# Four bias passes in a row ahead of eight fp32 passes, instead of one ahead of each pair

## Chip, core and metric

The kernel runs on one core of a Trainium2 chip. The metric is device time in microseconds (us) of one execution; three runs of the kernel before gave a median of 1156.69 us (1154.6 to 1160.1). The profile is of one further execution, which took 1157.85 us; its span, from the first to the last instruction, is 1156.1 us.

## What is computed

128 graphs of 64 nodes with 128 features each, 8192 tokens in all, go through two layers. Each layer is a graph step and a mixture-of-experts feed-forward step, with a residual sum around each:

```python
x = x + graph_attention(layernorm(x), adj)              # layer 0
x = x + shared_ffn(layernorm(x)) + routed(layernorm(x)) # top 2 of 8 experts, hidden 512
x = x + gated_graph_convolution(layernorm(x), adj)      # layer 1
x = x + routed(layernorm(x))                            # top 2 of 8 experts, hidden 256

# an expert (and the shared network alike):
h = gelu(x @ W1 + b1)
y = h @ W2 + b2
```

The change touches the last line alone: how `b2` (for the shared network `b2s`) comes into the sum.

## The kernel before, in words

The tokens are cut into 16 blocks of 512. A block goes through graph part A (attention) and later through graph part C (convolution), each cut into some ten named operations. The program is laid out in 40 beats: beats 0 to 15 start A of blocks 0 to 15, beats 16 to 31 start C of them, and eight more follow. Tables of numbers (`PE_AT`, `DVE_AT` and so on) say in which of ten slots of which beat an operation stands; the generator `order` turns them into one fixed instruction order for each engine, and semaphores join the engines. Between the operations of A and C stand the feed-forward **units**, spread over the slots of each beat.

A unit is 512 rows. There are 16 shared units ("S", one for each block, beats 2 to 17) and 80 routed units ("F"): for each of the two layers and four groups of four blocks, ten units of four tiles of 128 rows, each tile with one expert. GpSimd (POOL) scatters normalised tokens to their slots in HBM by indirect DMAs (`scatter`, L580), the DMA queue of SyncE loads them transposed into `xs_t` (L489), the unit runs, its result goes to HBM (`ys`, L541), and POOL gathers it back (`gather`, L595).

A unit consists of steps, one for each 128 hidden features: 4 for S and for F of layer 0, 2 for F of layer 1. `up_product` (L1111) makes the first product of a step in PSUM tile `ps_h` in fp16, three passes for each tile (high and low halves, L1149 to L1151), after one pass that writes the bias `b1` of all four tiles (L1142). ScalarE (ACT) applies gelu into the fp32 tile `h32`. `down_product` (L1159), two steps behind, adds the step's share of the second product to the PSUM tile `ps_y`: four fp32 products of 128 by 128 by 128, one for each column block `c` of 128 (L1176 for S, L1189 for F). Each fp32 product shows in the trace as two LDWEIGHTS and two MATMUL rows; a MATMUL row is called a pass here.

In the **first** step of a unit each column block also gets its bias: a small fp16 product whose stationary operand has 40 rows (the biases of all experts in the rows of `brow`, twice, high and low halves, picked by `is_of` or `one_of`), L1174 for S and L1186 for F. It is issued just ahead of the fp32 product of the same column block. Only the very first of them has `start=True`, which clears the bank's written marks; each other one lands on columns that nothing of this unit has written. An F product reads its expert's weights at an address in registers, which TensorE's sequencer works out just before it (the rows "ISA").

When the last step is done, ACT copies `ps_y` out (L699, F) or VectorE (DVE) adds it to `X` (L1032, S). There are two `ps_y` tiles, so a unit's first step waits for the reader of the unit two before it (`y_free`).

Of the kernel before, what the change touches and what calls it, by code (L numbers as in the profile page):

```python
# [13 lines left out]
P = 128  # L14
D = 128
C = 4
# [7 lines left out]
T = 128  # L24
UNIT = 512
TPU = UNIT // T
# [32 lines left out]
def mk_adj_ffn_kernel(  # L59
# [153 lines left out]
    with ExitStack() as ctx:  # L213
        def sb(name, shape, dt=F32):
            return ctx.enter_context(nc.sbuf_tensor(name, shape, dt))
# [56 lines left out]
        BR = HALF + E  # L272
        B1 = (0, K0 * P)
        B2 = (B1[1] + K1 * P, B1[1] + K1 * P + D)
        BT, B2S = B2[1] + D, B2[1] + 2 * D
        BROWS = B2S + D
        brow = sb("brow", [BR, BROWS], F16)
        brow_f = ysb[0:BR].rearrange("p a b -> p (a b)")[:, 0:BROWS]
        one_of = sb("one_of", [BR, 2, P], F16)
# [58 lines left out]
        is_of = sb("is_of", [P, NR, 2, TILES_MAX], F16)  # L338
# [46 lines left out]
        def route_no(layer, g):  # L385
            return layer * NG + g
# [656 lines left out]
        def _(pe):  # L1043
# [110 lines left out]
            def y_free(n):  # L1154
                if n >= 2:
                    done = y_add if units[n - 2][0] == "S" else y_out
                    pe.wait_ge(done, KIND_NO[n - 2] + 1)

            def down_product(q):  # L1159
                n, k = STEP[q]  # L1160
                u = units[n]
                y = ps_y[n % 2]
                first, last = q == FIRST[n], q == LAST[n]
                pe.wait_ge(gelu, q + 1)
                if first:
                    y_free(n)
                    if n == 0:
                        pe.wait_ge(w2s_in, 16)
                        pe.wait_ge(setup_dve, 11)
                if u[0] == "S":  # L1170
                    for c in range(C):
                        o = y[:, c * D:(c + 1) * D]
                        if first:
                            pe.matmul(o, one_of[:, 1, :], brow[:, B2S:B2S + D], start=c == 0, stop=False,  # L1174
                                      skip_group_check=True)
                        ins = pe.matmul(o, h32[q % 4][:, c * P:(c + 1) * P], w2s[:, k, :], start=False,  # L1176
                                        stop=last, skip_group_check=True)
                else:
                    _, layer, g, m = u
                    r = route_no(layer, g)  # L1180
                    for c in range(C):
                        o = y[:, c * D:(c + 1) * D]
                        i = c * P // T
                        if first:
                            tile = m * TPU + i
                            pe.matmul(o, is_of[0:BR, r, 1, tile:tile + 1].to_broadcast([BR, P]),  # L1186
                                      brow[:, B2[layer]:B2[layer] + D], start=c == 0, stop=False, skip_group_check=True)
                        w = w2[layer][:, bass.ds(experts[n][i], 1), k, :].rearrange("p e d -> p (e d)")
                        ins = pe.matmul(o, h32[q % 4][:, c * P:(c + 1) * P], w, start=False, stop=last,  # L1189
                                        skip_group_check=True)  # L1190
                ins.then_inc(down, 1)
# [3 lines left out]
            for name, b in order(PE_AT):  # L1195
# [14 lines left out]
                if name == "wh":  # L1210
                    for c in range(C):
                        ins = pe.matmul(s0[:, c * D:(c + 1) * D], xt_a[:, c * P:(c + 1) * P], gat_w[:],
                                        start=True, stop=True)
# [42 lines left out]
                if name == "down":  # L1256
                    down_product(b)
# [22 lines left out]
```

## Time and profile before

| | |
|---|---|
| three runs | 1156.69 us median, 1154.6 to 1160.1 |
| profiled execution | 1157.85 us |
| its span | 1156.1 us |
| TensorE, pass busy time | 945.7 us (82%) |
| TensorE, weight loads | 731.3 us (63%) |
| VectorE | 500.1 us (43%) |
| ScalarE | 413.5 us (36%) |
| GpSimd | 588.4 us (51%) |
| mean granted TensorE clock | 0.894 of 2.4 GHz |

PE stands for TensorE's matmul passes, PEld for its weight loads, POOL for GpSimd, SP for SyncE. Passes are pipelined, so that a row's duration is a latency; what a pass costs in a stream is the distance from its start to the start of the next. In the rows, "128*128" after a tile name is the stationary operand's shape in the array, "40*128" one of 40 rows.

### The profile page before, as it was taken

The numbers are of one execution on the slowest core, as the hardware profiler recorded it, in microseconds if no ns is written. First come the engines' busy times: TensorE is split into PE (matmuls) and PEld (weight loads), VectorE is DVE, ScalarE is ACT, GpSimd is POOL, SyncE is SP. The second block draws the span as 40 slices with busy tenths as digits, with TensorE's granted clock in tenths as the row PEclk, the third lists the DMA queues.
The fourth block names the chain that finished last, engine by engine and source line by source line (L and its number), as shares of the span: only waits on it lengthen the run. The fifth ranks groups of instructions, "written<-read, shape, count | busy, mean of one in ns | idle before, by whom it ended". The sixth has DMA issues, their size and how long they took to land.

```text
span 1156.1 us, 23443 instructions
## 1 busy us (share of the span) xinstructions
PE 945.7 (82%) x8032; PEld 731.3 (63%) x8032; DVE 500.1 (43%) x1885; ACT 413.5 (36%) x642; POOL 588.4 (51%) x611
## 2 busy tenths in 40 slices
PE   5586878999999999999999999799599707937920
PEld 4465656777777777777777777576477505725710
DVE  5777677343353432634446443274248331300101
ACT  2453353443444433444444443244144312312300
POOL 2112663423034643467633676447663776477755
PEclk9997888999999999999999999798589866977965
DMA  8623343223322235354434443365445324626642
GB/s 233 165 65 85 93 112 64 62 57 79 72 60 59 71 81 97 79 101 102 116 79 98 98 108 74 79 133 124 114 109 122 101 69 104 153 89 126 136 129 70
DMA packets 248751, 114.62 MB, mean 99 GB/s; under 512 B 163450, under 2 KB 239284, under 8 KB 248644
## 3 DMA queue, kind: packets, MB, share of 16 engines
q1 hardware_dynamic: 232260, 79.54, 31.2%
q0 software_dynamic: 16384, 33.59, 10.2%
q8 instruction: 75, 1.23, 0.4%
q14 instruction: 32, 0.26, 0.1%
HBM read 32.33 MB, written 47.19 MB: 69 GB/s over the span
## 4 chain that ended last, share of the span: by engine, by line
PE 61%; POOL 14%; DVE 10%; issue 7%; DMA 5%; SPq 3%; ACT 0%; POOLq 0%; ACTq 0%
PE ps_y L1189 19%; POOL xs L580 8%; PE ps_h L1149 6%; PE ps_h L1142 6%; POOL gy L595 5%; PE ps_y L1176 5%; PE ps_h L1151 4%; PE ps_h L1150 4%; PE ps_y L1186 3%; DMA xt_f<-xhl 3%; DMA xs_t<-xs 1%; PE ps_s L1246 1%; PE ps_s L1078 1%; PE ps_s L1224 1%; PE ps_s L1046 1%
## 5 line engine op out<-in xcount | busy, mean ns | idle before, releaser
L580 POOL DMA_INDIRECT xs<-xhl,slot_u x256 | 258.1, 1008 | 124.4 <-issue 73.4
L595 POOL DMA_INDIRECT gy<-ys,slot_u x256 | 247.5, 967 | 99.9 <-issue 73.7
L694 ACT ACTIVATE h<-ps_h 128x512 f32<-128x512 f32 x240 | 141.7, 597 | 422.4 <-PE ps_h L1151 420.4
L1189 PE MATMUL ps_y<-w2p,h 128*128 x1280 | 208.9, 292 | 0.0
L1189 PEld LDWEIGHTS ps_y<-w2p,h 128*128 128x128 f32 x1280 | 164.5, 191 | 12.4
L1142 PE MATMUL ps_h<-is_of,brow 40*128 40x512 f16 x240 | 96.6, 403 | 84.1 <-DMA xs_t<-xs 75.7
L1189 PE MATMUL ps_y<-w,h 128*128 x640 | 131.0, 322 | 0.0
L1149 PE MATMUL ps_h<-xs_t,w1p_h 128*128 128x128 f16 x640 | 117.2, 222 | 0.0
L1151 PE MATMUL ps_h<-xs_t,w1p_l 128*128 128x128 f16 x640 | 115.5, 219 | 0.0
L1150 PE MATMUL ps_h<-xs_t,w1p_h 128*128 128x128 f16 x640 | 115.5, 219 | 0.0
L1189 PEld LDWEIGHTS ps_y<-w,h 128*128 128x128 f32 x640 | 93.6, 205 | 11.5
L1142 PEld LDWEIGHTS ps_h<-is_of,brow 40*128 40x128 f16 x240 | 22.4, 93 | 113.0 <-issue 88.3
L1176 PE MATMUL ps_y<-w2s,h 128*128 128x128 f32 x512 | 89.1, 306 | 0.0
L1149 PEld LDWEIGHTS ps_h<-xs_t,w1p_h 128*128 x640 | 62.3, 97 | 36.6 <-issue 36.6
L1176 PEld LDWEIGHTS ps_y<-w2s,h 128*128 128x128 f32 x512 | 75.2, 208 | 10.7 <-issue 2.2
L570 POOL TENSOR_TENSOR rs_f<-var_f,neg_half 128x4 f32<-128x4 f32 x16 | 16.8, 1049 | 117.2 <-DVE var_f L748 117.2
L1186 PE MATMUL ps_y<-brow,is_of 40*128 40x128 f16 x320 | 73.7, 230 | 0.3 <-ACT h L694 0.3
L1038 DVE TENSOR_TENSOR X<-X,gy 128x512 f32<-128x512 f32 x16 | 11.1, 694 | 133.3 <-DMA gy<-ys,slot_u 133.3
L1149 PE MATMUL ps_h<-xs_t,w_h 128*128 128x128 f16 x320 | 67.2, 240 | 0.0
L1151 PE MATMUL ps_h<-xs_t,w_l 128*128 128x128 f16 x320 | 67.1, 240 | 0.0
L1150 PE MATMUL ps_h<-xs_t,w_h 128*128 128x128 f16 x320 | 67.1, 239 | 0.0
L691 ACT ACTIVATE h<-ps_h,cols 128x512 f32<-128x512 f32 x64 | 43.9, 686 | 56.9 <-PE ps_h L1125 55.6
(197 smaller groups left out, 1745.6 us busy)
## 6 DMA issues: line engine op xcount, KB each, us to landing
ys<-ysb SPq DMA_DIRECT2D x80, 256.0 KB
xs<-adj_b SPq DMA_DIRECT2D x2, 2560.0 KB, 16.2
X<-in_x SPq DMA_DIRECT2D x16, 256.0 KB, 3.3
xs<-xhl,slot_u POOLq DMA_INDIRECT x256
gy<-ys,slot_u POOLq DMA_INDIRECT x256
result<-X SPq DMA_DIRECT2D x16, 256.0 KB
adj_a<-in_adj SPq DMA_DIRECT2D x16, 128.0 KB, 3.0
gy<-in_L_ffn_W1p SPq DMA_DIRECT2D x8, 256.0 KB, 4.0
```

Source lines behind the costliest of these rows:

```text
L570: pool.tensor_tensor(ln.rs[:], ln.var[:], neg_half[:, 0:C], ALU.pow).then_inc(ln.rstd, 1)
L580: pool.indirect_dma_start(xs_d[r % 2], bass.IndirectOffsetOnAxis(ap=slot_u[:, r, k, j:j + 1], axis=0), xhl[:, r % 2, j, :], None).then_inc ...
L595: pool.indirect_dma_start(gy[:, n % 2, k, c, :], None, ys_d[layer, GROUP_OF[b]], bass.IndirectOffsetOnAxis(ap=slot_u[:, r, k, c0 + c:c0 + ...
L691: act.activation(h32[b % 4][:], ps_h[b % 2][:], ACT.Gelu, bias=cols[:, k:k + 1], scale=1.0 / WSCALE).then_inc(gelu, 1)
L694: act.activation(h32[b % 4][:], ps_h[b % 2][:], ACT.Gelu, scale=1.0 / WSCALE).then_inc(gelu, 1)
L1142: pe.matmul(h[:], brow[:, B1[layer] + k * P:B1[layer] + (k + 1) * P], chosen, start=True, stop=False, skip_group_check=True)
L1149: pe.matmul(h[:, t], wh, xs[:, 0, t], start=False, stop=False, skip_group_check=True)
L1150: pe.matmul(h[:, t], wh, xs[:, 1, t], start=False, stop=False, skip_group_check=True)
L1151: ins = pe.matmul(h[:, t], wl, xs[:, 0, t], start=False, stop=i == TPU - 1, skip_group_check=True)
L1176: ins = pe.matmul(o, h32[q % 4][:, c * P:(c + 1) * P], w2s[:, k, :], start=False, stop=last, skip_group_check=True)
L1186: pe.matmul(o, is_of[0:BR, r, 1, tile:tile + 1].to_broadcast([BR, P]), brow[:, B2[layer]:B2[layer] + D], start=c == 0, stop=False, skip_gr ...
L1189: ins = pe.matmul(o, h32[q % 4][:, c * P:(c + 1) * P], w, start=False, stop=last, skip_group_check=True)
```

## The change

In the first step of a unit the four bias passes are issued together, ahead of the four fp32 products. Nothing is added or left out: the same 384 bias passes (4 in each of 96 units) with the same operands, and `start=True` still only on the first.

```diff
                 if u[0] == "S":
+                    for c in range(C if first else 0):
+                        pe.matmul(y[:, c * D:(c + 1) * D], one_of[:, 1, :], brow[:, B2S:B2S + D], start=c == 0, stop=False,
+                                  skip_group_check=True)
                     for c in range(C):
                         o = y[:, c * D:(c + 1) * D]
-                        if first:
-                            pe.matmul(o, one_of[:, 1, :], brow[:, B2S:B2S + D], start=c == 0, stop=False,
-                                      skip_group_check=True)
                         ins = pe.matmul(o, h32[q % 4][:, c * P:(c + 1) * P], w2s[:, k, :], start=False,
                                         stop=last, skip_group_check=True)
                 else:
                     _, layer, g, m = u
                     r = route_no(layer, g)
+                    for c in range(C if first else 0):
+                        tile = m * TPU + c * P // T
+                        pe.matmul(y[:, c * D:(c + 1) * D], is_of[0:BR, r, 1, tile:tile + 1].to_broadcast([BR, P]),
+                                  brow[:, B2[layer]:B2[layer] + D], start=c == 0, stop=False, skip_group_check=True)
                     for c in range(C):
                         o = y[:, c * D:(c + 1) * D]
                         i = c * P // T
-                        if first:
-                            tile = m * TPU + i
-                            pe.matmul(o, is_of[0:BR, r, 1, tile:tile + 1].to_broadcast([BR, P]),
-                                      brow[:, B2[layer]:B2[layer] + D], start=c == 0, stop=False, skip_group_check=True)
                         w = w2[layer][:, bass.ds(experts[n][i], 1), k, :].rearrange("p e d -> p (e d)")
                         ins = pe.matmul(o, h32[q % 4][:, c * P:(c + 1) * P], w, start=False, stop=last,
                                         skip_group_check=True)
```

On TensorE, the first step of a routed unit of layer 0, behind the last pass of the first product (L1151; "ISA" is the working out of an expert's address, and the bias line is L1186 before and L1183 after):

```order
 L1151 MATMUL ps_h<-xs_t,w1p_l 128x128
-L1186 MATMUL ps_y<-brow,is_of 128x128
-L1189 ISA
-L1189 MATMUL ps_y<-w2p,h_0 128x128
-L1186 MATMUL ps_y<-brow,is_of 128x128
-L1189 ISA
-L1189 MATMUL ps_y<-w2p,h_0 128x128
+L1183 MATMUL ps_y<-brow,is_of 128x128 x4
+L1189 ISA
+L1189 MATMUL ps_y<-w2p,h_0 128x128
+L1189 ISA
+L1189 MATMUL ps_y<-w2p,h_0 128x128
```

Before, bias and fp32 product alternate four times; after, one run of four bias passes is followed by one run of four fp32 products with their address rows.

The same place of a shared unit, on TensorE (L1174 before is L1172 after):

```order
 L1125 MATMUL ps_h<-xt_f,w1s_h 128x512
-L1174 MATMUL ps_y<-brow,one_of 128x128
-L1176 MATMUL ps_y<-w2s,h_0 128x128
-L1174 MATMUL ps_y<-brow,one_of 128x128
-L1176 MATMUL ps_y<-w2s,h_0 128x128
-L1174 MATMUL ps_y<-brow,one_of 128x128
-L1176 MATMUL ps_y<-w2s,h_0 128x128
-L1174 MATMUL ps_y<-brow,one_of 128x128
-L1176 MATMUL ps_y<-w2s,h_0 128x128
+L1172 MATMUL ps_y<-brow,one_of 128x128 x4
+L1176 MATMUL ps_y<-w2s,h_0 128x128 x4
```

What stands before and behind is as it was. The instruction orders of VectorE, ScalarE, GpSimd and SyncE are the same in both kernels.

## Rows read from the trace of the kernel before

**Rows 1.** The page: busy time of each engine

```profile
PE 945.7 (82%) x8032; PEld 731.3 (63%) x8032; DVE 500.1 (43%) x1885; ACT 413.5 (36%) x642; POOL 588.4 (51%) x611
```

**Rows 2.** Chain of waits: shares of 200 to 725 us, then of 1043 to 1106 us

```profile
by line: PE ps_y L1189 32.7%; PE ps_h L1149 9.7%; PE ps_h L1142 9.5%; PE ps_h L1151 6.6%; PE ps_h L1150 6.6%; PE ps_y L1176 6.5%; PE ps_y L1186 4.7%; PE ps_s L1246 2.3%; PE ps_s L1078 2.2%; PE ps_s L1046 1.7%; PE ps_s L1081 1.3%; PE ps_s L1
...
by line: PE ps_y L1189 41.5%; PE ps_h L1149 11.5%; PE ps_h L1142 11.2%; PE ps_y L1186 10.2%; PE ps_h L1151 8.1%; PE ps_h L1150 8.0%; DMA xs_t<-xs 7.7%; ACT ysb L699 1.0%; issue 0.9%
```

**Rows 3.** Windows: PE, PEld, DVE, ACT, POOL busy; clock; DMA share, GB/s

```profile
440.00:725.00 285.00, 275.64 (x2658) 218.42 (x2657) 135.54 (x509) 120.88 (x190) 157.29 (x156) 0.98 0.43 94
725.00:833.00 108.00, 85.51 (x698) 65.39 (x696) 46.98 (x178) 35.61 (x55) 64.59 (x65) 0.78 0.49 111
```

**Rows 4.** Timeline of TensorE: first step of a routed unit at 301 us

```profile
301.12 0.22 PE L1150 MATMUL ps_h<-xs_t,w1p_h 128*128 128x128 f16 x1
301.12 0.10 PEld L1151 LDWEIGHTS ps_h<-xs_t,w1p_l 128*128 x1
301.18 0.22 PE L1151 MATMUL ps_h<-xs_t,w1p_l 128*128 128x128 f16 x1
301.32 0.09 PEld L1186 LDWEIGHTS ps_y<-brow,is_of 40*128 40x128 f16 x1
301.33 0.23 PE L1186 MATMUL ps_y<-brow,is_of 40*128 40x128 f16 x1
...
303.22 0.49 PE L1189 MATMUL ps_y<-w2p,h 128*128 x2
303.64 0.39 PE L1142 MATMUL ps_h<-is_of,brow 40*128 40x512 f16 x1
303.96 0.23 PE L1149 MATMUL ps_h<-xs_t,w1p_h 128*128 128x128 f16 x1
304.02 0.22 PE L1150 MATMUL ps_h<-xs_t,w1p_h 128*128 128x128 f16 x1
```

**Rows 5.** Timeline of TensorE: end of a shared unit's first step

```profile
456.39 0.49 PE L1176 MATMUL ps_y<-w2s,h 128*128 128x128 f32 x2
456.71 0.38 PE L1123 MATMUL ps_h<-xt_f,w1s_h 128*128 128x512 f16 x1
456.93 0.38 PE L1124 MATMUL ps_h<-xt_f,w1s_l 128*128 128x512 f16 x1
```

**Rows 6.** Chain of waits: runs of 24 and of 8 fp32 passes, start, us

```profile
478.74 2.73 PE ps_y L1189 x24
...
850.69 0.95 PE ps_y L1189 x8
...
646.61 1.80 PE ps_s L1246 x8
```

**Rows 7.** Windows of L1186 alone (passes, loads, clock), 200 us on

```profile
200.00:725.00 525.00, 36.33 (x160) 14.85 (x160) 0.99 0.37 83
833.00:886.00 53.00, 5.45 (x24) 2.23 (x24) 0.88 0.51 111
955.00:996.70 41.70, 4.83 (x20) 1.90 (x20) 0.75 0.59 127
1043.00:1106.00 63.00, 9.13 (x40) 3.72 (x40) 0.91 0.60 130
```

**Rows 8.** Windows of L1174 alone, the bias passes of shared units

```profile
0.00:200.00 200.00, 8.14 (x36) 3.32 (x36) 0.90 0.44 117
200.00:725.00 525.00, 6.33 (x28) 2.58 (x28) 0.99 0.37 83
```

**Rows 9.** Timeline of POOL: start, us, instruction [idle before, what ended it]

```profile
644.59 1.06 POOL L570 TENSOR_TENSOR rs_g<-var_g,neg_half 128x4 f32<-128x4 f32 x1 [4.13 <-DVE var_g L748]
...
672.32 1.06 POOL L570 TENSOR_TENSOR rs_g<-var_g,neg_half 128x4 f32<-128x4 f32 x1 [1.38 <-DVE var_g L748]
...
888.38 1.07 POOL L595 DMA_INDIRECT gy<-ys,slot_u  x1 [12.87 <-DVE X L1040]
...
1109.25 0.94 POOL L595 DMA_INDIRECT gy<-ys,slot_u  x1 [7.36 <-DMA ys<-ysb]
```

## The prediction

> **What bounds the kernel now.** First the busy times of the page: TensorE is busy for 82% of the span, the next engine, POOL, for 51% [rows 1]. That is an average over unlike stretches, so I went on to the chain of waits. From 200 to 725 us it consists almost wholly of TensorE's lines, and so it does in the last stretch of units, 1043 to 1106 us [rows 2]. In between, and after 1106 us, POOL's indirect DMAs take over for whole stretches. TensorE also sets two shorter pieces: the units from 833 us on, for whose stored results POOL stands idle 12.87 us until 888.38 [rows 9] (the row names a VectorE instruction as releaser; the gather there is the first of a group, which by the program waits for the last unit's store), and the units between 955 us and the rank products at 996.7 us.
>
> Then the timeline of TensorE at one first step of a routed unit, and there the distance from start to start [rows 4]. Three things are to be seen. Two fp16 passes of full height start 0.06 us apart (301.12, 301.18), and the load for the second starts with the pass before it, so it is hidden. The bias pass comes 0.15 us after its forerunner, and its load starts at 301.32, only just ahead of it: the load is not hidden. And the four pairs of bias and fp32 product take from 301.33 to 303.64, 2.31 us or 0.578 us each.
>
> **What a change of height costs.** The 40-row pass is dear on both sides. Entering: the bias pass starts 0.15 after its forerunner instead of 0.06, and after an fp32 pair a 40-row pass comes 0.42 after the pair's start (303.22 to 303.64 [rows 4]), a full-height fp16 pass 0.32 (456.39 to 456.71 [rows 5]). So some 0.10 to enter. Leaving: L1142, 40 rows and 512 columns, is followed after 0.32 (303.64 to 303.96 [rows 4]), a full-height pass of 512 columns after 0.22 (456.71 to 456.93 [rows 5]). Again 0.10. It is the height that costs and not the type, since fp32 to fp16 at full height pays nothing of the kind. Besides, the second pass of the fp32 product behind a bias starts late: 0.42 for pass one to the next bias is two distances of 0.21, where fp32 passes in a long run stand (2.73 - 0.95) / 16 = 0.111 apart [rows 6].
>
> **The change in a unit.** Before: 2.31 us from the first bias pass to whatever follows. After, with x for the distance between two bias passes in a row: 3x, then 0.158 from the last bias to the first fp32 pass (0.578 - 0.42), 0.21 to the second pass, six distances of 0.111 (0.67), and 0.21 from the last pass into the next 40-row pass: 3x + 1.24. The saving is 1.07 - 3x. The entry into the first bias and the exit behind the last fp32 pass are the same in both.
>
> No row shows two 40-row passes in succession, so x is bounded. Below: 0.056, the full-height distance of the same type and width (304.02 - 303.96 and 301.18 - 301.12 both round to 0.06 [rows 4]); 128 columns have to stream in any case. Above: 0.158, a bias pass with its load wholly exposed, which is what it costs today before an fp32 pass. I take x = 0.06: the row nearest to it has the same element type, the same width and no change of height between the passes, and a change of height is what I found to cost. That gives **0.89 us a unit**; with x = 0.158 it gives 0.59.
>
> Against this speaks a rule of the Trainium skill ("TensorE: Matmul & The Clock Gate", Part 3, "What overlaps and what doesn't"): a weight load overlaps passes in flight only when its row group differs. All four bias passes use the same rows, so by it each would expose its load and x would be the upper bound. The trace does not bear the rule out at full height, where loads of the same rows start one pass ahead; at 40 rows no row of this case decides.
>
> Costed at nothing: the expert addresses, now worked out for four products in succession, because the steps that are not first do that already at 0.95 us for eight passes [rows 6]; the other engines' work, whose order doesn't change; the waits ahead of the first bias pass, which stay where they are. `ps_y` is ready earlier, never later. Issuing bias passes ahead delays the first fp32 product by 3x, for which nobody waits, because the step's semaphore is raised by its last pass.
>
> **Where it counts.** 200 to 725 us: 160 + 28 bias passes [rows 7, 8], 47 units: 47 x 0.89 = 41.8 us. 833 to 886 us: 24 passes, 6 units [rows 7], 5.3 us; POOL's idle 12.87 us [rows 9] has room for it. 955 to 996.7 us: 20 passes, 5 units, 4.5 us. 1043 to 1106 us: 40 passes, 10 units, 8.9 us, but here something else is late next: POOL ends its earlier gathers 7.36 us before the last group's first one at 1109.25 [rows 9], and keeps a distance of 0.3 between gathers, so only 7.1 us can be had. Before 200 us there are 36 passes [rows 8]; the chain holds only 4 of them, and transposing DMAs and VectorE lead: one unit, 0.9. The other units lie beside POOL's runs: nothing. Sum 59.6 us.
>
> Off goes friction in the beats of part C. From one rs_g of POOL to the next, 644.59 to 672.32, are 27.7 us, of which POOL stands idle 1.38 [rows 9]; two units there would save 1.8. So such beats get 1.4. With similar trifles elsewhere (VectorE's and ACT's turns in a shortened beat) I take off 3 us, between 0 and 10. Net 56.6 us: 1157.85 - 56.6 = 1101.3 for the profiled execution. The median of the runs is 1.2 lower, so 1100, and I say 1101.
>
> **The rivals.**
> *Each bias pass exposes its load* (x = 0.158). For it: today's bias passes all do. Against: every one of those stands at a change of height. It gives 47 x 0.59 = 27.7, and 3.5, 3.0, 5.9 and 0.6 behind it, 40.7 us, less 1: **1117**. Chance 0.14. It is what the rule of the Trainium skill cited above ("TensorE: Matmul & The Clock Gate", Part 3) would make of the change.
>
> *POOL or VectorE binds in part C*. From 440 to 725 us POOL is busy 157.3 of 285 us [rows 3], and with 0.3 us between its indirect DMAs more like 198, in an order that waits in turn for VectorE. If half the saving of the 24 units there (21 us) is lost, the time is **1110**. Against: 87 us of room on average, and TensorE hardly waits. Chance 0.12.
>
> *It doesn't do what it says*, the distances stay what they are for a cause I don't see (a pause per pass rather than per change of height). Time 1157. Against: L1142 and the bias passes pay it only at such changes. Chance 0.02.
>
> *The clock gives it back, and more.* From 440 to 725 us the granted clock is 0.98, from 725 to 833 us, where TensorE is busy 79% of the time, 0.78 [rows 3]; eight fp32 passes at 646.61 us took 1.80 us against 0.95 in a dense stretch [rows 6]. A TensorE that gets done early waits more, and may fall to 1.2 GHz in part C. Work at that level costs twice its time, so to lose the 56.6 us and 6 more, 125 us more of this stretch's 285 would have to run at it: the mean clock there would have to fall from 0.98 below 0.76. Against: the clock falls when TensorE has time to spare, so the loss fills waits first. The time would be over 1163. Chance 0.02.
>
> **How the numbers follow.** The forecast has 0.70, the rivals 0.14, 0.12, 0.02 and 0.02. The range holds the forecast with its friction from 0 up and x down to its bound, plus some 5 us for what may be gained elsewhere (the first 200 us hold 36 bias passes, of which I count 4), 1091; and above it POOL's case and the exposed load with the friction of 3: 1120. What a measurement of this kernel can tell from no change is about 0.5%, 6 us. Faster by more: 0.95. Within: 0.03. Slower by more: 0.02.
>
> **What would show it.** In the timeline of a first step: four bias passes 0.06 apart, the loads of the second to fourth ahead of their passes, and 1.4 us from the first bias pass to the next L1142 instead of 2.31. Passes of L1189 less than 292 ns in the mean, because three of four late second passes are gone. The last gather group starts with almost no idle time ahead of it. The stretch of TensorE that took 525 us takes some 485. Wrong I would be with bias passes 0.15 apart or more; with TensorE waiting for VectorE's or POOL's results in part C by tens of us; or with a granted clock in part C well under 0.95.

## The result, and the profile after

The changed kernel took 1103.07 us in the median of 4 runs (1098.72 to 1105.38), against 1158.39 us for the kernel before: a ratio of 0.9516, 95% interval 0.949 to 0.9542. The forecast was 1101. The profiled execution took 1101.16 us with a span of 1099.4 us, 56.7 less than the span before.

The page of the changed kernel, busy time of each engine (as [rows 1]):

```profile
PE 860.9 (78%) x8032; PEld 696.5 (63%) x8032; DVE 499.8 (45%) x1885; ACT 412.1 (37%) x642; POOL 590.8 (54%) x611
```

The instruction counts are as they were, and so is the work of all engines but TensorE, which is busy 85 us less. The 1280 passes of L1189 of layer 0 last 283 ns in the mean, where it was 292, as the prediction said that they would be shorter.

The timeline of the same first step in the changed kernel, TensorE's passes and loads (as [rows 4]; runs of one line are merged, with their count):

```profile
291.84 0.10 PEld L1151 LDWEIGHTS ps_h<-xs_t,w1p_l 128*128 x1
291.90 0.22 PE L1151 MATMUL ps_h<-xs_t,w1p_l 128*128 128x128 f16 x1
292.04 0.22 PEld L1183 LDWEIGHTS ps_y<-brow,is_of 40*128 40x128 f16 x4
292.05 0.39 PE L1183 MATMUL ps_y<-brow,is_of 40*128 40x128 f16 x4
292.37 0.97 PEld L1189 LDWEIGHTS ps_y<-w2p,h 128*128 128x128 f32 x8
292.37 1.16 PE L1189 MATMUL ps_y<-w2p,h 128*128 x8
293.46 0.39 PE L1142 MATMUL ps_h<-is_of,brow 40*128 40x512 f16 x1
293.78 0.23 PE L1149 MATMUL ps_h<-xs_t,w1p_h 128*128 128x128 f16 x1
```

From the first bias pass to the next L1142 are 293.46 - 292.05 = 1.41 us instead of 2.31. Four loads take 0.22 us altogether, though one alone takes 0.09: they overlap, and so do the passes. From the first bias pass to the first fp32 pass are 0.32 us, which is three distances and one exit. The entry into the run (0.15 behind L1151) and the exit of L1142 (293.46 to 293.78, 0.32) are unchanged.

Windows of L1183 alone, in the stretch that answers to the first of [rows 7]: passes, loads, clock, DMA share, GB/s:

```profile
200.00:680.00 480.00, 15.94 (x160) 9.01 (x160) 0.99 0.41 90
```

The 160 passes that held TensorE for 36.33 us of latency now hold it for 15.94.

### The profile page after: what moved, and what is told of

Its sections match the earlier page's. It is cut to its first block, busy times and chain, and to the rows that moved or that the text cites. A ratio compares the mean times of both kernels' runs of the same rounds, so it can differ in the third digit from the quotient of the medians.

```text
span 1099.4 us, 23443 instructions
## 1 busy us (share of the span) xinstructions
PE 860.9 (78%) x8032; PEld 696.5 (63%) x8032; DVE 499.8 (45%) x1885; ACT 412.1 (37%) x642; POOL 590.8 (54%) x611
## 4 chain that ended last, share of the span: by engine, by line
PE 54%; POOL 19%; DVE 12%; issue 8%; DMA 5%; ACT 1%; SPq 1%; POOLq 0%; ACTq 0%; DVEq 0%
PE ps_y L1189 15%; POOL gy L595 9%; POOL xs L580 9%; PE ps_h L1149 5%; PE ps_h L1142 5%; PE ps_y L1176 4%; PE ps_h L1151 4%; PE ps_h L1150 4%; DMA xt_f<-xhl 3%; PE ps_s L1046 2%; PE ps_s L1224 2%; PE ps_y L1183 1%; PE ps_s L1078 1%; PE ps_s L1246 1%; PE ps_h L1123 1%
## 5 line engine op out<-in xcount | busy, mean ns | idle before, releaser
L1189 PE MATMUL ps_y<-w2p,h 128*128 x1280 | 177.7, 283 | 0.1
L1142 PE MATMUL ps_h<-is_of,brow 40*128 40x512 f16 x240 | 97.0, 404 | 97.2 <-DMA xs_t<-xs 80.3
L1189 PEld LDWEIGHTS ps_y<-w2p,h 128*128 128x128 f32 x1280 | 155.8, 192 | 6.4 <-issue 0.5
L1151 PE MATMUL ps_h<-xs_t,w1p_l 128*128 128x128 f16 x640 | 116.3, 220 | 0.0
L1142 PEld LDWEIGHTS ps_h<-is_of,brow 40*128 40x128 f16 x240 | 22.4, 93 | 126.1 <-issue 100.2
L1189 PE MATMUL ps_y<-w,h 128*128 x640 | 97.3, 301 | 0.0
L1189 PEld LDWEIGHTS ps_y<-w,h 128*128 128x128 f32 x640 | 84.3, 206 | 4.7 <-issue 1.2
L1149 PEld LDWEIGHTS ps_h<-xs_t,w1p_h 128*128 x640 | 62.5, 98 | 36.6 <-issue 36.6
L1176 PEld LDWEIGHTS ps_y<-w2s,h 128*128 128x128 f32 x512 | 71.8, 209 | 8.0 <-issue 2.2
L1176 PE MATMUL ps_y<-w2s,h 128*128 128x128 f32 x512 | 76.6, 298 | 0.0
L1151 PE MATMUL ps_h<-xs_t,w_l 128*128 128x128 f16 x320 | 66.8, 239 | 0.0
L1150 PEld LDWEIGHTS ps_h<-xs_t,w1p_h 128*128 x640 | 63.0, 99 | 0.0
```

The costliest lines, as they stand in the source:

```text
L1142: pe.matmul(h[:], brow[:, B1[layer] + k * P:B1[layer] + (k + 1) * P], chosen, start=True, stop=False, skip_group_check=True)
L1149: pe.matmul(h[:, t], wh, xs[:, 0, t], start=False, stop=False, skip_group_check=True)
L1150: pe.matmul(h[:, t], wh, xs[:, 1, t], start=False, stop=False, skip_group_check=True)
L1151: ins = pe.matmul(h[:, t], wl, xs[:, 0, t], start=False, stop=i == TPU - 1, skip_group_check=True)
```

## Where the time came from

Points of the program that can be told apart in both traces, and how far each has moved:

| point | before, us | after, us | earlier by | gained since the point above |
|---|---|---|---|---|
| first routed unit (L1142) | 202.2 | 200.5 | 1.7 | 1.7 |
| TensorE starts group 0 of layer 1 (L1142) | 733.0 | 690.4 | 42.6 | 40.9 |
| TensorE starts group 1 of layer 1 (L1142) | 833.74 | 790.02 | 43.7 | 1.1 |
| POOL's rs_g behind four of its units | 870.78 | 825.97 | 44.8 | 1.1 |
| first gather behind VectorE's L1040 | 888.38 | 843.59 | 44.8 | 0.0 |
| first scatter of the last group | 1001.14 | 950.59 | 50.6 | 5.8 |
| end of the span | 1156.1 | 1099.4 | 56.7 | 6.1 |

The rows of it in the kernel before that do not stand above, from the timelines of TensorE and POOL:

```profile
202.22 0.39 PE L1142 MATMUL ps_h<-is_of,brow 40*128 40x512 f16 x1
...
733.00 0.58 PE L1142 MATMUL ps_h<-is_of,brow 40*128 40x512 f16 x1 [5.53 <-DMA xs_t<-xs]
...
833.74 0.58 PE L1142 MATMUL ps_h<-is_of,brow 40*128 40x512 f16 x1 [12.45 <-DMA xs_t<-xs]
...
870.78 1.06 POOL L570 TENSOR_TENSOR rs_g<-var_g,neg_half 128x4 f32<-128x4 f32 x1 [4.81 <-DVE var_g L748]
...
1001.14 1.00 POOL L580 DMA_INDIRECT xs<-xhl,slot_u  x1 [12.19 <-DVE slot_u L943]
```

And in the changed kernel; first all of TensorE's L1142 (durations min/median/max, first and last start), then its timeline, then POOL's, with the idle time before each row:

```profile
L1142 PE MATMUL ps_h<-is_of,brow x240: 373/387/607, 200.5 to 1040.5; 40*128 40x512 f16 x120
```

```profile
690.44 0.58 PE L1142 MATMUL ps_h<-is_of,brow 40*128 40x512 f16 x1 [5.92 <-DMA xs_t<-xs]
...
790.02 0.58 PE L1142 MATMUL ps_h<-is_of,brow 40*128 40x512 f16 x1 [14.46 <-DMA xs_t<-xs]
```

```profile
635.87 1.15 POOL L570 TENSOR_TENSOR rs_g<-var_g,neg_half 128x4 f32<-128x4 f32 x1
...
665.75 1.07 POOL L570 TENSOR_TENSOR rs_g<-var_g,neg_half 128x4 f32<-128x4 f32 x1 [2.54 <-DVE var_g L748]
...
825.97 1.07 POOL L570 TENSOR_TENSOR rs_g<-var_g,neg_half 128x4 f32<-128x4 f32 x1 [1.77 <-DVE var_g L748]
...
843.59 1.07 POOL L595 DMA_INDIRECT gy<-ys,slot_u  x1 [12.89 <-DVE X L1040]
...
950.59 1.00 POOL L580 DMA_INDIRECT xs<-xhl,slot_u  x1 [8.54 <-PE ps_h L1151]
...
1048.69 0.94 POOL L595 DMA_INDIRECT gy<-ys,slot_u  x1 [0.30 <-issue]
```

Three things are to be seen. The rs_g that had 1.38 us to wait [rows 9] now has none (635.87): in that turn of part C POOL has become the later one, as the friction term supposed. In the tail no gather is left with more than some 0.3 us of idle time: POOL works through from 950.59 to the end, where it waited 7.36 us before. And the wait of 12.9 us ahead of the gather on VectorE's L1040 is as long as before.

## The experiments

Each was timed against the kernel before on the same chip. Ratios are to it.

**1. No change of height, the order of before.** Only the second product's bias passes get 128 rows; the added rows hold zeros. The bias passes of the first product and of the gate keep their 40 rows by slices.

```diff
-        brow = sb("brow", [BR, BROWS], F16)
-        brow_f = ysb[0:BR].rearrange("p a b -> p (a b)")[:, 0:BROWS]
-        one_of = sb("one_of", [BR, 2, P], F16)
+        brow = sb("brow", [P, BROWS], F16)
+        brow_f = ysb[:].rearrange("p a b -> p (a b)")[:, 0:BROWS]
+        one_of = sb("one_of", [P, 2, P], F16)
...
-                            pe.matmul(o, is_of[0:BR, r, 1, tile:tile + 1].to_broadcast([BR, P]),
+                            pe.matmul(o, is_of[:, r, 1, tile:tile + 1].to_broadcast([P, P]),
                                       brow[:, B2[layer]:B2[layer] + D], start=c == 0, stop=False, skip_group_check=True)
```

> The order of before (bias pass, fp32 product, four times), but the stationary operand of the second product's bias passes has 128 rows instead of 40; the added rows hold zeros. Theory of height (a pass of 40 rows next to passes of 128 costs 0.10 us on each side): the four pairs have no change of height left, a pair costs 0.056 + 0.165 + 0.111 = 0.33 us instead of 0.578, a unit saves 0.98 us with its entry, and the kernel takes as long as the changed one or up to 6 us less, 1097 to 1104, though bias and product still alternate. Theory of type or alternation (what costs is fp16 next to fp32): no gain, about 1157. Theory of same columns (the fp32 product waits for the bias pass that has just written its columns): no gain, about 1157.

Measured: 1099.10 us, ratio 0.9465 (0.9424 to 0.9506). The timeline of its first step, TensorE:

```profile
296.49 0.22 PE L1151 MATMUL ps_h<-xs_t,w1p_l 128*128 128x128 f16 x1
296.55 0.22 PE L1186 MATMUL ps_y<-brow,is_of 128*128 128x128 f16 x1
296.60 0.44 PE L1189 MATMUL ps_y<-w2p,h 128*128 x2
296.88 0.22 PE L1186 MATMUL ps_y<-brow,is_of 128*128 128x128 f16 x1
...
297.60 0.44 PE L1189 MATMUL ps_y<-w2p,h 128*128 x2
297.97 0.39 PE L1142 MATMUL ps_h<-is_of,brow 40*128 40x512 f16 x1
```

The pair takes 0.33 us (296.55 to 296.88) instead of 0.578, though fp16 and fp32 alternate and each product follows on the bias of its own columns. The entry is down to 0.06. This kernel has the whole gain of the change without the change; that it is 4 us faster still is within the noise, since the two intervals overlap. The theories of type and of same columns, which both expected 1157, fall.

**2. A bias always ahead by one column.** In the loop over `c`, the bias passes issued ahead of product `c` come from a table, `((0, 1), (2,), (3,), ())`, for shared and routed units:

```diff
-                        if first:
-                            tile = m * TPU + i
-                            pe.matmul(o, is_of[0:BR, r, 1, tile:tile + 1].to_broadcast([BR, P]),
-                                      brow[:, B2[layer]:B2[layer] + D], start=c == 0, stop=False, skip_group_check=True)
+                        for e in ((0, 1), (2,), (3,), ())[c] if first else ():
+                            tile = m * TPU + e * P // T
+                            pe.matmul(y[:, e * D:(e + 1) * D], is_of[0:BR, r, 1, tile:tile + 1].to_broadcast([BR, P]),
+                                      brow[:, B2[layer]:B2[layer] + D], start=e == 0, stop=False, skip_group_check=True)
```

> 40 rows as before, order: bias 0, bias 1, product 0, bias 2, product 1, bias 3, product 2, product 3. No product follows directly on the bias pass of its own columns, but there are still three runs of bias passes instead of four. Theory of height: the steps add up to 0.06 + 3 x 0.368 + 2 x 0.21 + 0.43 = 2.01 us instead of 2.31, a third of the gain: 0.30 x 66 units = 19 to 20 us, about 1138. Theory of same columns: the whole gain, about 1102.

Measured: 1139.21 us, ratio 0.9830 (0.9785 to 0.9876), that is 20 us. One run of bias passes fewer gives a third of the gain. That no product follows on the bias of its own columns any more gives nothing to be seen beyond it.

**3. Two runs of two.** The same with the table `((0, 1), (), (2, 3), ())`.

> 40 rows, order: bias 0, bias 1, product 0, product 1, bias 2, bias 3, product 2, product 3. Theory of height: two runs instead of four, 1.71 us instead of 2.31, two thirds of the gain: about 0.60 x 66 = 39 us, about 1119. A gain that comes from anything that only the full run of four gives (a queue that fills, say) would be less than a third of it.

Measured: 1121.63 us, ratio 0.9657 (0.9614 to 0.9700), 40 us. With four runs 0, three 20, two 40 and one 56 us gained: each run of 40-row passes that goes is worth about as much as the one before, and by the medians, each good to some 5 us, the last a little less. One stretch of the traces tells it more sharply: from the first L1142 to the first L1142 of layer 1. With three runs (experiment 2):

```profile
202.15 0.39 PE L1142 MATMUL ps_h<-is_of,brow 40*128 40x512 f16 x1
...
717.61 0.58 PE L1142 MATMUL ps_h<-is_of,brow 40*128 40x512 f16 x1 [5.60 <-DMA xs_t<-xs]
```

and with two:

```profile
199.31 0.39 PE L1142 MATMUL ps_h<-is_of,brow 40*128 40x512 f16 x1
...
702.63 0.58 PE L1142 MATMUL ps_h<-is_of,brow 40*128 40x512 f16 x1 [5.37 <-DMA xs_t<-xs]
```

The stretch takes 530.8 us before and, as a measure of its noise, 530.5 in the trace of experiment 4, where the units in it are as before. It takes 515.5 with three runs, 503.3 with two and 489.9 with one: 15.3, 27.5 and 40.9 us gained, where thirds of 40.9 would be 13.6 and 27.3. So here the steps are even, and what the medians lack with one run is lost behind this stretch, some of it to POOL in the tail (experiment 4).

**4. The last group alone.** The run of four only where `(layer, g) == (1, 3)`.

```diff
-                        if first:
+                        for e in (((0, 1, 2, 3), (), (), ()) if (layer, g) == (1, 3) else ((0,), (1,), (2,), (3,)))[c] if first else ():
```

> The changed order in the ten routed units of the last group alone (layer 1, group 3), everything else as before. TensorE saves 8.9 us there. If POOL's queue is late next, as the row before 1109.25 us says with its 7.36 us of idle time, the kernel gains 7.1 us at most (ratio about 0.994) and POOL's wait ahead of the last group of gathers is gone; if it is not, 8.9 us (0.992). If the last stretch doesn't count, nothing.

Measured: 1150.76 us, ratio 0.9907 (0.9873 to 0.9941). In the median that is 11 us, with an interval from 7 to 15, too wide to tell 7.1 from 8.9. The trace shows what POOL does. POOL's timeline of this kernel, from the first scatter of the last group, and at the last group of gathers:

```profile
1003.91 1.01 POOL L580 DMA_INDIRECT xs<-xhl,slot_u  x1 [12.14 <-DVE slot_u L943]
...
1105.40 0.94 POOL L595 DMA_INDIRECT gy<-ys,slot_u  x1 [0.47 <-issue]
```

POOL's 7.36 us have become 0.47, and from 1003.91 to the end of the 1152.7 us span are 148.8 us, where it was 1156.1 - 1001.14 = 155.0: 6.2 us gained, and POOL then works without a break. It is POOL that limits the tail. The 11 us of the median are more than that; 6.2 lies just under the interval, and what the rest is stays open.

**5. The bias run twice.** In the changed kernel each bias pass is issued twice with half the factor, eight in a row.

```diff
-                    for c in range(C if first else 0):
+                    for e in range(2 * C if first else 0):
+                        c = e % C
...
-                dve.tensor_scalar(is_of[:, r, 1, 0:nt], texp_f[:, 0:nt], row_no[:], 1.0 / WSCALE, ALU.is_equal,
+                dve.tensor_scalar(is_of[:, r, 1, 0:nt], texp_f[:, 0:nt], row_no[:], 0.5 / WSCALE, ALU.is_equal,
```

> The changed kernel with its run of four bias passes issued twice, each with half the factor (0.5 / 256), so eight 40-row passes in a row and the same sum. Theory of height: four more passes at 0.056 us each, 0.22 us a unit, on some 56 units before the last stretch and 3 us or less in it: 12 to 15 us above the changed kernel, about 1116. If a 40-row pass in a run exposed its load (the prediction's upper bound of 0.158), 0.63 us a unit, some 38 us: about 1141.

Measured: 1119.84 us, ratio 0.9678 (0.9615 to 0.9741). Its timeline of a first step, TensorE:

```profile
296.51 0.62 PE L1185 MATMUL ps_y<-brow,is_of 40*128 40x128 f16 x8
297.06 1.16 PE L1191 MATMUL ps_y<-w2p,h 128*128 x8
```

From the first bias pass to the first fp32 pass are 0.55 us for eight and 0.32 for four: 0.057 each. In the median it is 17 us above the changed kernel, 2 more than expected, which the intervals allow, and far from the 38 of exposed loads.

**6. Both together.** The run of four, and 128 rows for the second product's bias passes.

> Both together: bias passes of the second product in a run of four and with 128 rows. Theory of height: nothing of 0.10 to enter, 0.10 to leave; the unit's first step takes 3 x 0.056 + 0.056 + 0.165 + 6 x 0.111 + 0.207 = 1.26 us from the first bias pass to the next L1142, against 1.42 changed and 1.42 with 128 rows and alternating, and it saves 0.10 more at the entry. Over the changed kernel 0.26 us x 57 units = 15 us: about 1088; over the alternating one with 128 rows 9 us. If POOL and VectorE have become the bound in part C by then, half of it.

Measured: 1092.08 us, ratio 0.9437 (0.9386 to 0.9487). Better than the changed kernel by 11 us where 15 were expected, and by the intervals not to be told from experiment 1. In the stretch of experiment 3 it is: 480.2 us, against 487.9 in experiment 1 and 489.9 changed. There the run of four is worth 7.7 us also at full height, 0.16 us on each of 47 units.

**7 and 8. 128 rows everywhere,** in the first product's bias passes (L1142) and the gate's as well, in the changed order and in that of before.

```diff
-                chosen = is_of[0:BR, r, 0, m * TPU:(m + 1) * TPU].unsqueeze(2).to_broadcast([BR, TPU, T])
+                chosen = is_of[:, r, 0, m * TPU:(m + 1) * TPU].unsqueeze(2).to_broadcast([P, TPU, T])
```

> As full_grp, and the bias passes of the first product (L1142, 240 of them) and of the gate (64) have 128 rows too. Each change of height that goes saves 0.10 us on a side: 0.20 x 160 steps between 200 and 725 us = 32 us, 0.2 x 36 for the gate = 7 us, and some 10 us in the later stretches, if TensorE remained the bound: about 1040. But POOL alone needs 26.3 us for a turn of part C, and turns are at some 28 us already, so in that part little is left to be had: I expect half of it there, 1055 to 1070.

> The order of before, with all bias passes at 128 rows. Alternating costs 4 x 0.33 - 1.16 = 0.17 us a unit over the run of four when no height changes (three late second fp32 passes of 0.054 each). Theory of height: 5 to 9 us above full_all where TensorE binds, less where POOL does; so nearly all of the change's gain is had without the change. If the order has a worth of its own beyond that, the distance is larger than 10 us.

Measured: 1063.66 us, ratio 0.9187 (0.9140 to 0.9234), in the changed order; 1066.35 us, ratio 0.9223 (0.9172 to 0.9275), in the order of before. The order is worth 3 to 4 us once no height changes, within the noise of the two medians; in the stretch of experiment 3, 460.7 against 465.7 us, it is worth 5. The first of them beats both kernels of this case, by 39 us the changed one.

**9 and 10. Which heights pay.** The order of before, with 64 and with 72 rows in the second product's bias passes; one run each.

> The order of before, the second product's bias passes with 64 rows. One look, for the distances in a first step. If the price is for every height other than that of the neighbours, a pair of bias and product stays at 0.578 us and the kernel near 1157; if it is for using less than the array's full rows in steps of 32, the same. If already 64 rows count as full, 0.33 us a pair and about 1099.

> The same with 72 rows. If the price falls away as soon as more than half of the rows are used, 0.33 us a pair and about 1099; if a pass pays for every height other than its neighbours', 0.578 us and about 1157. I expect the first, with 0.6: the rows of the trace name the operand's height as it stands in the program, which tells neither.

Measured: 1161.21 us with 64 rows, 1094.96 us with 72. Timeline of a first step with 64 rows:

```profile
299.33 0.22 PE L1151 MATMUL ps_h<-xs_t,w1p_l 128*128 128x128 f16 x1
299.48 0.23 PE L1186 MATMUL ps_y<-brow,is_of 64*128 64x128 f16 x1
299.63 0.49 PE L1189 MATMUL ps_y<-w2p,h 128*128 x2
300.06 0.23 PE L1186 MATMUL ps_y<-brow,is_of 64*128 64x128 f16 x1
```

and with 72 rows:

```profile
293.37 0.22 PE L1151 MATMUL ps_h<-xs_t,w1p_l 128*128 128x128 f16 x1
293.42 0.22 PE L1186 MATMUL ps_y<-brow,is_of 72*128 72x128 f16 x1
293.48 0.44 PE L1189 MATMUL ps_y<-w2p,h 128*128 x2
293.75 0.22 PE L1186 MATMUL ps_y<-brow,is_of 72*128 72x128 f16 x1
```

0.58 us a pair against 0.33. A pass of 64 rows pays next to one of 128; a pass of 72 pays nothing, though its height differs from its neighbours' too. The stretch of experiment 3 says the same: 530.8 us with 64 rows, as before, and 488.0 with 72, as with 128 (487.9).

**11. L1142 alone with 128 rows,** the rest as before.

> The order of before and 40 rows in the second product, but the first product's bias passes (L1142, 240 of them) with 128 rows. Theory of height: 0.10 us less on each side of every L1142 whose neighbour has 128 rows, 0.20 x 160 = 32 us between 200 and 725 us, and 6 to 8 us in the later stretches that TensorE leads: about 1118. Theory of same columns or of alternation in the second product only: nothing, about 1157.

Measured: 1113.39 us, ratio 0.9601 (0.9561 to 0.9642), 46 us. The price is not of the second product alone; the 40-row passes of the first product pay it too. Expected were 39. The traces show where: the stretch of experiment 3 takes 501.6 us, 29.2 less where 32 were expected, and the rest of the span gives 15 where 6 to 8 were expected. Why it gives so much was not followed.

## Why the prediction was right

**The mechanism** was the right one for the 40 rows of this kernel. Going from 128 rows to 40 and back costs on both sides, the fp32 product behind it starts late, and neither the type nor the neighbourhood of bias and product has a part in it (experiments 1, 2, 11). As a rule it was put too widely, though: 72 rows next to 128 are a change of height as well, and cost nothing. What costs is the step between at most 64 rows and at least 72. Why TensorE takes longer there no run shows. And not all of the late second fp32 pass comes from the height: behind a bias pass of 128 rows it is still late, since a pair takes 0.33 us (experiment 1), where one bias pass and two fp32 passes at their distances in a run would take 0.056 + 2 x 0.111 = 0.28. That is what the run of four still gains at full height.

**x**, the one unknown of the sum, was taken as 0.06 by the row of the same type and width; it is 0.057 (experiment 5). The unit takes 1.41 us against 1.42 computed (3 x 0.06 + 1.24). The rival in which each bias pass exposes its load falls. With it goes, for this case, the rule of the Trainium skill that a load overlaps passes in flight only when its row group differs ("TensorE: Matmul & The Clock Gate", Part 3): four loads of 40 rows, all into the same rows, take 0.22 us together where one takes 0.09, all of it within 0.22 us of the first pass's start, when that pass is still in flight; and at 128 rows a load starts together with the pass before its own (301.12 in [rows 4]).

**200 to 725 us.** 41.8 less the friction of 3 were expected, and 40.9 came up to the first unit of layer 1. So the friction was put too high: POOL became late in some turns, but TensorE hardly waited longer for it. What TensorE waited for in all between 200 and 680 us of the changed kernel (us in total, times, longest):

```profile
PE ps_s L1078 <- DVE f_b L1008: 9.1, 4, 2.3
PE ps_h L1142 <- ACT h L694: 1.4, 2, 1.1
```

Before, from 200 to 725 us, the same two were 9.1 and 0.2. The rival in which POOL or VectorE binds in part C falls. Between the first units of group 0 and of group 1 of layer 1 the prediction counted nothing, and 1.1 us came.

**833 to 886 us** is the term of the sum that failed: 5.3 us were expected and 1.1 came. Two errors are in it. I read POOL's wait at 888.38 as one for the last unit's store, against the row, which named VectorE's L1040. The row was right: from rs_g to that gather it is 17.60 us before and 17.62 after, VectorE comes to L1040 only behind the routing work of its queue, and so two of the six units that I counted lie beside it. For the four that count, 3.6 us, the clock is the other error. Windows of this piece (us, then PE, PEld, DVE, ACT, POOL busy, the granted clock, DMA share, GB/s), in the kernel before:

```profile
833.74:870.78 37.04, 34.76 (x301) 25.89 (x302) 14.80 (x61) 14.53 (x23) 18.73 (x20) 0.83 0.49 106
```

in the changed kernel:

```profile
790.02:825.97 35.95, 33.66 (x301) 26.24 (x302) 14.80 (x61) 14.31 (x23) 19.86 (x20) 0.75 0.62 111
```

and with two runs of two (experiment 3):

```profile
805.11:843.92 38.81, 36.52 (x301) 27.70 (x302) 14.81 (x61) 14.34 (x23) 19.06 (x19) 0.72 0.49 102
```

It begins behind 12.45 us (before) and 14.46 us (changed) in which TensorE waits for `xs_t`. Inside the piece TensorE idles 2.3 us in each of the three, so that waits explain none of the difference. At 0.83 the clock was at its lower level for a third of 37.04 us, 12.6; at 0.75 for half of 35.95, 18.0. The 5.4 us more at the lower level cost about half of that, 2.7, and 3.6 - 2.7 = 0.9 us is what was to be seen. With two runs of two the piece has become longer than before, with 2.4 us less to do. Length times clock gives what the piece would take at full clock: 30.7 us before, 27.0 changed, 27.9 with two runs. These are 3.7 and 2.8 us less than before, and by the units it should be 3.6 and 2.4. In experiment 1 the piece was granted 0.79 and took 33.97 us, and there 3.1 us of the gain are to be seen:

```profile
793.88:827.85 33.97, 31.68 (x301) 25.46 (x302) 14.81 (x61) 14.32 (x23) 19.61 (x20) 0.79 0.65 116
```

This is the rival of the clock that gives gain back, in one place and in small. That the clock takes the missing time is shown by the rows of this piece in four kernels; why it was granted less is not, and since one execution of each was traced, neither is how far this share differs from one execution to the next. In the dense stretch to 680 us it stayed at 0.99.

**955 to 996.7 us.** 4.5 expected, 5.8 came between the two points of the table; where the 1.3 more come from was not followed.

**The tail.** 7.1 expected by POOL's idle time, 6.1 and 6.2 measured (the changed kernel and experiment 4); POOL's own run from the last scatters to the end varies by some 1.5 us between the kernels in which it has no break (148.1 us in experiment 6, 148.8 changed, 149.7 with 128 rows everywhere in the changed order). The break shrinks with the runs: 7.36 us with four of them, 4.91 with three, 1.90 with two, none with one. That POOL and not TensorE sets it now is shown by its row at 1048.69 us.

**Before 200 us.** 0.9 expected and 1.7 read, but this point lies between 199 and 206 us in the profiles of the other kernels here, so that neither number is a measurement.

That the sums agree to 0.1 us, 56.6 expected and 56.7 measured between the two profiled executions, is luck: 4.2 us too many at 833 to 886 us and 1.0 too many in the tail stand against 2.1 too few up to 725 us, 1.1 too few from there to 833 us, 1.3 at 955 to 996.7 us and 0.8 before 200 us. What the prediction had right is the gain of a unit and the places where it counts, but for the one.

## What to carry to other kernels

A matmul pass whose stationary operand has 40 or 64 rows, between passes of 128, cost about 0.1 us on each side at the full clock here, and let a following fp32 product start late; one of 72 rows did not. Look for such passes (biases, one-hot selections, short contractions) by the distance from start to start in a timeline, not by their durations; put them in one run, or better pad their operands with zero rows until this step is gone. Padding all of them gave 95 us here in the changed order and 93 in the order of before, where the change alone gave 55. Before you claim a gain in a stretch, ask what stands idle there and for how long: POOL's 7.36 us were the limit of the last stretch, whatever TensorE saved.

## What the runs showed that I had not expected

That the limit lies between 64 and 72 rows: 0.58 us a pair at 64, 0.33 at 72, both next to passes of 128. And that a shorter piece can be granted so much less clock that it takes longer: 38.81 us at 0.72 against 37.04 at 0.83.
